# NF4 down weights of a group made ahead of the next group's gate and up weights

**Trace summary.** One profiled execution on the slowest core, in us unless ns is written; L12 is line 12 of the kernel. 1 busy time (PEld: TensorE's weight loads), 2 busy tenths in 40 slices (PEclk: granted clock), 3 DMA queues, 4 the chain that ended last, 5 costly groups with the idle time before them and its releaser, 6 DMA issues.

```text
span 917.2 us, 11833 instructions
## 1 busy us (share of the span) xinstructions
PE 743.6 (81%) x4300; PEld 546.4 (60%) x4300; DVE 642.7 (70%) x1157; ACT 402.2 (44%) x477; POOL 355.1 (39%) x300
## 2 busy tenths in 40 slices
PE   1897656899699796997979779549599999938887
PEld 1664324567477565665657568437388789926555
DVE  5899986644568677887888786655675332499996
ACT  3756664575757566482866411224132111211111
POOL 1133021133454555365565554221263100046774
PEclk9999877999799999998999899769699999968999
DMA  8645677764455455374663201022021111100000
GB/s 290 190 146 176 192 242 251 251 209 146 147 176 173 156 189 186 126 230 143 207 207 118 89 24 43 24 58 70 0 70 46 34 45 31 47 9 11 24 24 34
DMA packets 56042, 110.85 MB, mean 121 GB/s; under 512 B 9760, under 2 KB 20672, under 8 KB 55984
## 3 DMA queue, kind: packets, MB, share of 16 engines
q1 hardware_dynamic: 42560, 78.69, 26.6%
q10 hardware_dynamic: 9040, 17.30, 5.6%
q0 software_dynamic: 4384, 14.09, 5.4%
HBM read 91.91 MB, written 18.15 MB: 120 GB/s over the span
## 4 chain that ended last, share of the span: by engine, by line
PE 51%; DVE 29%; issue 8%; DMA 5%; POOL 3%; ACT 3%; SPq 1%; ACTq 0%; DVEq 0%; POOLq 0%
PE bank L1051 13%; PE bank L1053 12%; PE bank L1052 12%; PE bank L1149 5%; DVE q_m L1548 4%; DVE q_a L1829 2%; DVE hot L1657 2%; DVE q_d L1838 2%; PE bank L1163 1%; DVE hot L1659 1%; PE bank L1191 1%; DVE wsum L1674 1%; DVE zt_l L1844 1%; POOL at_l L1947 1%; DVE q_a L1720 1%
## 5 line engine op out<-in xcount | busy, mean ns | idle before, releaser
L1417 ACT ACTIVATE hot<-rep,levels 128x2048 f16<-128x2048 f16 x96 | 193.5, 2053 | 17.1 <-ACT c L1380 9.3
L1884 POOL TENSOR_TENSOR q_a<-q_a,q_m 128x384 f32<-128x384 f32 (+3 forms) x66 | 77.9, 1180 | 169.0 <-DVE q_m L1551 168.8
L1149 PE MATMUL bank<-hot,diag 128*32 128x512 f16 x1392 | 92.1, 400 | 19.7 <-DVE wsum L1674 12.4
L1916 POOL TENSOR_TENSOR w_l<-wsum,w_h 128x512 fp32r<-128x512 f32 x46 | 63.8, 1387 | 100.9 <-ACT w_h L1425 100.9
L1051 PE MATMUL bank<-zt_h,w_h 128*128 128x512 f32 (+1 forms) x232 | 94.5, 407 | 9.4 <-DVE x L1762 7.3
L1053 PE MATMUL bank<-zt_h,w_l 128*128 128x512 f32 (+1 forms) x232 | 92.2, 397 | 0.0
L1052 PE MATMUL bank<-zt_l,w_h 128*128 128x512 f32 (+1 forms) x232 | 92.1, 397 | 0.0
L1051 PE MATMUL bank<-w_h,at_h 128*128 128x512 f32 x112 | 52.0, 464 | 38.3 <-issue 33.4
L1887 POOL TENSOR_TENSOR q_a<-q_a,q_m 128x384 f32<-128x384 f32 (+3 forms) x66 | 78.9, 1196 | 5.2
L1051 PE MATMUL bank<-w_h,xq_h 128*128 128x512 f32 (+1 forms) x192 | 73.0, 380 | 1.7 <-DVE w_l L1778 1.7
L1149 PEld LDWEIGHTS bank<-hot,diag 128*32 128x32 f16 x1392 | 32.4, 99 | 69.2 <-issue 21.7
(11 more groups left out here) (195 smaller groups left out, 1768.2 us busy)
## 6 DMA issues: line engine op xcount, KB each, us to landing
rep<-codes SPq DMA_DIRECT2D x58, 512.0 KB, 4.0
codes<-c SPq DMA_DIRECT2D x29, 256.0 KB, 3.9
raw<-in_codes_gu_t ACTq DMA_DIRECT2D x14, 512.0 KB, 4.6
sc<-in_scales_gu_t SPq DMA_DIRECT2D x56, 128.0 KB, 3.2
raw<-in_codes_attn_t ACTq DMA_DIRECT2D x8, 512.0 KB, 4.2
raw<-in_codes_down_t ACTq DMA_DIRECT2D x7, 512.0 KB, 4.8
sc<-in_scales_down_t SPq DMA_DIRECT2D x28, 128.0 KB, 3.0
wide_buf<-in_gate_flat SPq DMA_DIRECT2D x5, 512.0 KB, 4.1
```

Of the source, the lines that this page charges most:

```text
L1149: mm = PE.matmul(bank[32 * q:32 * q + 32, :], lhs, hots[plan.slot[hot_ring(t), (t, m)]][:, q, :], start=m == LOOK_ORDER[0] and part == 0, ...
L1417: S.activation(hots[plan.slot[hot_ring(t), (t, m)]][:], codes_in_place(t), ACT.Relu, bias=bias, scale=slope).then_inc(sem("ramp_act"), 1)
L1884: G.tensor_tensor(ua[:, 0:nq], ua[:, 0:nq], um[:, 0:nq], ALU.add).then_inc(own.sem, 1)
L1916: G.tensor_tensor(wl[:, k, :], wsum[t % 2][:], wh[:, k, :], ALU.subtract).then_inc(sem("made_pool"), 1)
```

**Starting point.**

| what | value |
|---|---|
| time, median of 3 runs | 921.58 us (921.41 to 922.32) |
| the profiled execution's own time | 918.47 us |
| its span | 917.2 us |
| TensorE busy | 743.6 us (81%) |
| VectorE busy | 642.7 us (70%) |
| ScalarE busy | 402.2 us (44%) |
| GpSimd busy | 355.1 us (39%) |
| mean granted TensorE clock | 0.915 |

**Reference program.**

```python
def _L1_attn_ref(x, codes_attn, scales_attn, codes_gu, scales_gu, codes_down, scales_down, ...):
    def _dequant(codes, scales):
        w = NF4[codes]                      # 16 levels
        O, I = w.shape
        w = w.reshape(O, I // 64, 64) * scales[:, :, None]
        return w.reshape(O, I)

    def _lin_lora(x, W, A, B):
        return x @ W.T + (x @ A.T) @ B.T
    ...
    x1 = x + o
    g = _lin_lora(x1, _dequant(codes_gu[0], scales_gu[0]), lora_A_h[4], lora_B_gu[0])
    u = _lin_lora(x1, _dequant(codes_gu[1], scales_gu[1]), lora_A_h[5], lora_B_gu[1])
    h = jax.nn.silu(g) * u
    d = _lin_lora(h, _dequant(codes_down, scales_down), lora_A_down, lora_B_down)
    return x1 + d

x = x + masked_projection(layernorm(x))     # block 1
x = x + int4_projection(layernorm(x))       # block 2
x = x + _L1_attn_ref(layernorm(x), ...)     # block 3: the NF4 block
x = x + _L1_ffn_ref(layernorm(x), ...)      # block 4: FP4, inner width 1376
```

**Patch.** Ahead of the next group's two gate and up jobs, the list of weight jobs now has the down job of the group. All other lines are the same; the planner works out every wait, slot and load from the list.

```diff
     add_gate_up(0)
     for g in range(NG):
+        add_down(g)
         if g + 1 < NG:
             add_gate_up(g + 1)
-        add_down(g)
     return jobs, n_attn, last_of
```

**Effect.** New time over old: 0.9654, so faster.

| | before | after |
|---|---|---|
| time, median | 921.5 us (919.11 to 922.32, 4 runs) | 889.25 us (887.98 to 890.34, 4 runs) |
| ratio | 1 | 0.9654, 95% interval 0.9631 to 0.9676 |
| span of the profiled execution | 917.2 us | 889.0 us |

The kernel is 32 us faster; 902 us with a range of 893 to 913 had been forecast. The two profiled spans are 28.2 us apart, less than the medians, since the profiled execution before (918.47 us) was 3 us under its median and the one after (890.34 us) 1 us over its own.

A forecast was written before the change was run, and what follows sets the result against it. TensorE was taken to carry the path, stopped by late splits of down tiles, with VectorE the next limit. From 921.6 us, 26 us at most (19.8 waits, 6.4 slow matmuls) less and 7 us given back: 902 us, range 893 to 913.

The forecast's parts named there:

- 902 us: Whole kernel: forecast time, from 921.6 us less 26 us at most, plus 7 us given back; range 893 to 913 us.
- The wait is the split of the down tile behind the last gate and up product: Gate, up and down stage: TensorE's "issue" waits, 24.7 us, are for the down tile's late split, ahead of six down stages.
- Five waits, of which four go: 19.8 us: Down products, about 300 to 590 us: of five "issue" waits, 24.7 us in all, four go, saving 19.8 us.
- The last down job keeps its late split, and gate and up tiles still come in time: Weight maker, new order: only the last down job, which nothing follows, is split late; gate and up tiles are not delayed.
- The clock gives back 6.4 us, 1.6 us for each of four waits: Down matmuls behind each removed wait: about 8 slow ones at 0.2 us extra, 1.6 us each, 6.4 us in all saved.
- VectorE takes 7 us back: Gate, up and down stage: VectorE, the next limit, already stops TensorE for 12.2 us; 7 us of the gain is lost.
- The other side, VectorE's queue making the bank waits grow by more than 26 us: Weight tiles closer to VectorE's bank-freeing additions: bank waits grow over 26 us, ending about 925 us; slower given 0.05.

**Why the forecast was right in its mechanism and short in its size.**

The main cause of the measured outcome: in the old order the last tile of each group's down weights was split into its high and low halves only just ahead of its use, at the end of what ScalarE and GpSimd had queued, and TensorE stood still for it ahead of six of the seven first down stages, 33.4 us in all. The changed list of jobs takes five of these waits away, 29.3 us, and the time fell from 921.5 to 889.25 us. That it is the place of the split, and not the order of the making, is shown by a kernel that keeps the old list and plans the split after the second of the four products of the gate and up stage ahead of the down stage: it took 897.67 us, with only the wait ahead of the first down stage left, 8.7 us. With two weight steps taken earlier at the start as well it took 890.98 us, with none of the six waits left; for the first group these two steps move the making too.

Point by point:

- *The wait is the split of the down tile behind the last gate and up product.* Right. At each of the six waits before the change, and at the one left after it, TensorE started 0.09 to 0.11 us after the end of that tile's low half. It did not wait for the low half of the gate and up tile ahead of it in the queue: in a kernel with the two the other way round TensorE started while that one was still being made. It was not the whole of the queue, though: with the split put just ahead of VectorE's last gate and up product the kernel took 906.02 us, as it then stood behind the rounding of a block 4 weight on GpSimd; and ahead of the first down stage, in the kernel before, it stood behind two of the planes that ScalarE makes from the weight codes (3.98 us). The Trainium skill ("Perfetto Trace Analysis", section "Tensor Engine Instruction (MATMUL, LD_WEIGHTS)") says that ScalarE, VectorE and GpSimd take their instructions strictly in the order of their queues; the traces agree: at the first down stage the tile's sum was ready at 239.4 us, and its split began at 243.74 us, behind that other work on ScalarE.
- *Five waits, of which four go: 19.8 us.* This is the step that failed, and it made the forecast too small. The term is the idle time that the change takes away; it was taken from a window that began at 300 us. The stage begins before 230 us, and the first and longest of the waits, 8.73 us ahead of the first down stage at 245.8 us, lies outside. The code had been read as giving six such waits, and the rows showed five; that mismatch was not followed up. Measured it is five waits, 33.4 - 4.1 = 29.3 us: 8.7 us more for the missed wait, and 0.8 us since the one that stayed, 4.1 us, was shorter than the mean. What the missed wait is worth alone: with the first group's down job put back behind the next group's gate and up the changed kernel took 895.9 us, 6.7 us more (5.5 us by the ratios to the kernel before). The forecast also took the stage for one of about 300 to 590 us, where about 228 to 595 us is nearer.
- *The last down job keeps its late split, and gate and up tiles still come in time.* Right: 4.1 us remain there, and TensorE waits once for the low half of a gate and up tile, 0.8 us.
- *The clock gives back 6.4 us, 1.6 us for each of four waits.* Right in kind, and near in size partly by luck: five waits went, for which the same working gives 8.0 us. TensorE's busy time fell by 5.0 us in the stage's window, by 6.8 us from the program's start to the stage's end, and by 8.5 us in the whole kernel. At the third down stage, behind the 4.11 us pause, matmuls came 0.43 us apart eight times and then 0.23 us apart (the lines below). The granted clock of 240 to 265 us, where the long pause ended, was 0.75, and 1.00 in the same window after the change. The Trainium skill ("TensorE: Matmul & The Clock Gate", section "Wait — 56ns, not 53.3ns?") has 427 ns from start to start for 512 columns at 1.2 GHz and 216 ns at 2.4 GHz. The 0.43 us of this trace agrees with the first, and the 0.23 us is within 0.02 us of the second. The timeline of TensorE in the kernel before, 364.9 to 369 us (start, length):

```profile
365.68 0.63 PE L1053 MATMUL bank<-w_h,at_l 128*128 128x512 f32 x1
366.11 0.63 PE L1051 MATMUL bank<-w_h,at_h 128*128 128x512 f32 x1
...
368.66 0.39 PE L1051 MATMUL bank<-w_h,at_h 128*128 128x512 f32 x1
368.89 0.39 PE L1052 MATMUL bank<-w_l,at_h 128*128 128x512 f32 x1
```

- *VectorE takes 7 us back.* Right in these two traces: TensorE's waits for VectorE's addition onto `x`, which frees the products' PSUM banks, grew from 12.2 to 19.6 us, 7.4 us. The 7 us was a guess, and the closeness is partly luck: in the traces of the other kernels of 888 to 898 us these waits were 15.3 to 16.7 us.
- *902 us.* The forecast's own sum with five waits for four is 921.6 - 29.3 - 8.0 + 7 = 891.3 us, 2 us above the measured 889.25 us, so this one miscount explains nearly all of the miss. By the traces the sum is 29.3 for the waits and 5.0 for the clock, less 7.4: 26.9 us, against 27.0 us by which the stage got shorter. The rest of the 32 us is 1.2 us behind the stage and the 4 us by which the two profiled executions stood off their medians.
- *The other side, VectorE's queue making the bank waits grow by more than 26 us.* It did not come: VectorE went from 75% to 84% busy in the stage, and waits for it stopped TensorE ten times for 19.6 us. They are now the largest waits of the stage.

**What to carry to other kernels.**

A wait shown as "issue" can be a wait for another engine's work: here each time an instruction on GpSimd had ended 0.1 us ahead of the start, so look for such a one. When work is made ahead by a side maker, its last step for each item is best not left to the moment of use: where the maker blocks behind an item, finish that item first, or put the list so that something unblocked follows it. And take the sum of a repeated wait over the whole stage: when the count by the code and the count in the window differ, one of them is wrong.

**What the runs showed of the hardware.**

The place of one short instruction in a queue counted for more than its length: the low half of a tile takes 1.3 us on GpSimd and the high half 0.6 us on ScalarE, and the waits that they ended were 4.1 to 8.7 us long. With the pair planned just ahead of VectorE's last gate and up product the kernel took 14.2 us less than before, and with the pair planned two product steps further ahead 23.2 us less. A pause of 8.9 us on TensorE made the kernel only 6.7 us longer (5.5 us by the ratios, 0.9714 against 0.9654); without it TensorE's waits for VectorE were 4.3 us longer, 19.6 against 15.3 us.
